# TensorE turns the identity into a free bank, 45 times and then 30 times, ahead of layer 1's first normalized rows

**Profiler page.** The page is one execution under the profiler, slowest core; times in us unless marked ns, Lnnn a source line. Parts: engine busy times, 40 slices in busy tenths (PEclk is TensorE's granted clock), DMA queues, the critical chain, the costliest instruction groups (busy, mean ns, idle before and its releaser), DMA issues.

```text
span 1283.4 us, 27171 instructions
## 1 busy us (share of the span) xinstructions
PE 1170.1 (91%) x10082; PEld 909.4 (71%) x10098; DVE 874.9 (68%) x1603; ACT 693.0 (54%) x1322; POOL 452.0 (35%) x587
## 2 busy tenths in 40 slices
PE   7999968999999979999899999579999999978887
PEld 4566546777777458888688888468888888745565
DVE  1441216899998484555456555469999999769997
ACT  2122317889887323234544444247777777666664
POOL 0100012233321117744400000356565564256674
PEclk9899988999999999999899999779999999999999
DMA  7333134445661014210233333211111100000011
GB/s 258 115 115 111 74 117 151 166 136 171 201 215 30 2 50 148 103 63 1 71 100 99 99 97 99 72 30 32 34 29 32 35 26 19 2 5 30 30 34 38
DMA packets 64334, 103.93 MB, mean 81 GB/s; under 512 B 9104, under 2 KB 47680, under 8 KB 63696
## 3 DMA queue, kind: packets, MB, share of 16 engines
q1 hardware_dynamic: 50800, 58.14, 13.7%
q0 software_dynamic: 13408, 44.05, 10.7%
HBM read 60.22 MB, written 41.94 MB: 80 GB/s over the span
## 4 chain that ended last, share of the span: by engine, by line
PE 70%; POOL 8%; issue 7%; ACT 6%; DVE 5%; DMA 2%; SPq 2%; POOLq 0%; ACTq 0%; DVEq 0%
PE banks L825 7%; PE banks L833 5%; PE banks L783 5%; PE banks L854 4%; PE banks L867 4%; PE banks L657 4%; PE banks L648 3%; PE banks L1003 3%; POOL fpq L604 3%; PE banks L1005 3%; PE banks L1004 3%; PE banks L842 2%; PE banks L680 2%; PE banks L934 2%; PE banks L933 2%
## 5 line engine op out<-in xcount | busy, mean ns | idle before, releaser
L1510 DVE TENSOR_REDUCE rmax<-banks 128x16 f32<-128x2048 f32 x64 | 146.6, 2291 | 58.3 <-PE banks L783 57.6
L825 PE MATMUL banks<-ident,prob 128*128 128x128 f32 x1024 | 139.0, 279 | 15.4 <-ACT prob L1153 11.8
L1153 ACT COPY prob<-banks 128x512 f32<-128x512 f32 x256 | 137.8, 592 | 18.9 <-PE banks L825 18.3
L1517 DVE TENSOR_TENSOR prob<-banks,rmax 128x2048 f32<-128x2048 f32 x64 | 146.4, 2287 | 1.1
L513 POOL DMA_INDIRECT yrow<-placed_y,place x64 | 63.3, 989 | 208.4 <-DMA placed_y<-ey 192.5
L1180 ACT ACTIVATE prob<-prob 128x2048 f32<-128x2048 f32 x64 | 122.7, 1917 | 19.0 <-DVE prob L1517 18.9
L825 PEld LDWEIGHTS banks<-ident,prob 128*128 128x128 f32 x1024 | 111.8, 141 | 29.4 <-ACT prob L1153 18.9
L560 POOL DMA_INDIRECT placed_x<-mxn,place x64 | 63.9, 998 | 46.2 <-DVE tile_expert L1692 27.0
L466 POOL DMA_INDIRECT record<-qkv_table,idx x32 | 30.5, 953 | 139.6 <-PE banks L854 126.1
L498 POOL TENSOR_SCALAR k_pair<-kv,minus_z,half_s 128x256 f32<-128x256 f32 x64 | 38.4, 606 | 112.2 <-DVE kv L1536 112.2
L783 PE MATMUL banks<-k_pair,qT 32*128 32x256 f32 x1024 | 73.1, 404 | 0.0
(11 more groups left out here) (232 smaller groups left out, 3026.9 us busy)
## 6 DMA issues: line engine op xcount, KB each, us to landing
placed_x<-zeros SPq DMA_DIRECT2D x8, 1152.0 KB
ex<-placed_x SPq DMA_DIRECT2D x72, 128.0 KB, 2.1
placed_y<-ey SPq DMA_DIRECT2D x72, 128.0 KB, 1.7
qkv_table<-trec SPq DMA_DIRECT2D x16, 512.0 KB, 2.6
w_sb<-in_w SPq DMA_DIRECT2D x10, 512.0 KB, 5.2
wst<-in_w_gu POOLq DMA_DIRECT2D x4, 1024.0 KB, 6.0
out<-resid SPq DMA_DIRECT2D x32, 128.0 KB, 1.7
w_sb<-in_w SPq DMA_DIRECT2D x10, 256.0 KB, 4.4
```

Source lines behind the costliest of these rows:

```text
L825: mm = pe.transpose(PS[:, 4 + r % 2, c * P:(c + 1) * P], prob[:, b, 4 * r + c, :], ident[:])
L1153: nc.scalar.copy(prob[:, b, 4 * r:4 * r + 4, :].rearrange("p a n -> p (a n)"), PS[:, 4 + r % 2, :]).then_inc(a["pT"], 1)
L1510: dve.tensor_reduce(rmax[:], sc, AX.X, ALU.max).then_inc(a["rmax"], 1)
L1517: dve.tensor_tensor(prob[:, b], sc, spread(rmax[:], P), ALU.subtract).then_inc(a["shifted"], 1)
```

**Old kernel.**

| what | us |
|---|---|
| median of 3 runs | 1286.0 (1284.66 to 1286.0) |
| the profiled execution's own time | 1285.41 |
| its span | 1283.4 |
| TensorE busy | 1170.1 (91% of the span) |
| VectorE busy | 874.9 (68%) |
| ScalarE busy | 693.0 (54%) |
| GpSimd busy | 452.0 (35%) |
| mean granted TensorE clock | 0.97 |

**Computes.**

```python
h = _L0_tok_ref(x, L0_tok_codebook, ...)                 # token table, gelu MLP
h = h + _L0_attn_ref(_layernorm(h), L0_attn_g_ln, ...)
h = h + _L0_ffn_ref(_layernorm(h), ...)                  # y + z: 8 experts, top 2, and 2 shared
h = h + _L1_attn_ref(_layernorm(h), ...)
h = h + _L1_ffn_ref(_layernorm(h), ...)

def _L1_attn_ref(hidden_states, ...):
    qkv = lora_linear(hidden_states, w_attn, b_attn, la_attn, lb_attn)
    q, k, v = jnp.split(qkv, 3, axis=2)
    k = fake_quant(k, kv_scale, kv_zero_point)
    v = fake_quant(v, kv_scale, kv_zero_point)
    scores = jnp.einsum('bhqd,bhkd->bhqk', q, k) / math.sqrt(HEAD_DIM)   # causal
    out = jnp.einsum('bhqk,bhkd->bhqd', softmax(scores), v)
    return lora_linear(out, w_proj, b_proj, la_proj, lb_proj)
```

**Patch.** After its wait for the last routed tile (T["y"]), TensorE issues 45 transposes of the identity into bank 3, waits until sequence 0's two gathers have landed, and issues 30 more. Nobody reads what they write. Bank 3 was last used by the routed tiles and is written next by the first scores.

```diff
                 else:
                     pe.wait_ge(T["y"], NT)
+                    keep_busy(45)
+                    pe.wait_ge(y_gathered[0], 2 * 16)
+                    keep_busy(30)
...
             attention(0)
+
+            def keep_busy(n):
+
+                for i in range(n):
+                    pe.transpose(PS[:, 3, 0:P], ident[:], ident[:])
```

**After the run.** The kernel needs nearly the same time, 0.32% less.

| | kernel before | changed kernel |
|---|---|---|
| median, us | 1285.01 (22 runs) | 1281.34 (22 runs) |
| lowest to highest, us | 1280.75 to 1286.87 | 1275.68 to 1284.67 |
| profiled execution, its span | 1285.41, 1283.4 | 1282.92, 1280.9 |

The ratio to the kernel before is 0.9968, with a 95% interval of 0.9957 to 0.9979. The kernel became faster by 0.32%, which is 4.1 us (0.0032 x 1285), between 2.7 and 5.5 us.

The account below looks back on a forecast made before the run. A chain of latencies was taken to set the time in the stretch where the change acts. Saving 1.95 us in the first sequence, about 2.8 us in all, gave 1283.3 us, range 1280.0 to 1286.6.

Parts of the forecast that it names:

- The first sequence: First sequence's transposes and projections, if the clock is back before 827.5: save 0.3 + 1.65 = 1.95 us.
- The clock falls again before the second projections: TensorE waits 1.5 us for copies in each sequence, so the clock falls again; second projections stay at half clock.
- full clock up to the first scores: If the clock stayed full from the first sequence up to the first scores: about 5.2 us saved in all.
- The second values and the first scores: Second sequence's values and first scores: an early return of the clock there brings the total to about 2.8 us.
- The fill costs little: Before the first xn, 75 transposes end at about 828 against 827.5: 0 to 0.8 us of delay.
- the slower case: Clock returns late, fill delays first transpose by about 1.5 us, clock falls in first projections: 1287.5 us; slower by over 0.2%, 0.11.

Follow-up runs that it names:

- second comparison: The changed kernel with no edit run again, and the 60 later-wait transposes without the 75, each against the kernel before: ratios 0.9965 and 0.9974.

**Why the prediction was right, and where it missed.**

**Main cause.** TensorE's clock fell to 1.2 GHz at about 815 us, among the last routed tiles, and stayed there through the gap of 11.75 us ahead of layer 1's first normalized rows xn (granted clock 0.50). The transposes, which do nothing else than keep TensorE busy, bring it back to 2.4 GHz by 822, ahead of the real work at 827.9. The first 16 projections took 2.05 us instead of 3.70. With the transposes taken out and only their wait kept, they took 3.78 us again and the ratio to the kernel before was 1.0008 (0.9997 to 1.0019) instead of 0.9968. The stretch from the end of the last routed result's copy to the fourth sequence's row maximum took 53.2 us instead of 56.2. Everything behind it took 411.0 us in either kernel, so what is gained here arrives at the end.

**The first sequence: right.** The forecast was 0.3 us from its transposition and 1.65 from its projections, 1.95 in all. From the start of xn to the first values it was 7.01 us before (826.85 to 833.86) and 5.04 after (827.39 to 832.43), 1.97 less: 0.31 up to the start of the projections and 1.66 from there. That the first values save nothing was read from one profile, where they ran at full clock; with the wait alone they took 2.05 us, at half.

**The clock falls again before the second projections: right.** These were forecast to stay at half clock, and took 3.68 us. With 60 more transposes in the chain's later waits the clock stayed at 2.4 GHz throughout, they took 2.05 us, and the ratio became 0.9950. The price put on full clock up to the first scores was 5.2 us; in that run the first row maximum came 14.8 us after the start of xn (820.96 to 835.74) instead of 19.4, which is 4.6 us. Part of the difference is a cost of that run itself: the five added transposes behind the second values held the scores up by 0.5 us (1.81 us from the start of the one to the start of the other, against 1.27 in the changed kernel). Up to the fourth row maximum it was 6.1 us.

**The second values and the first scores: too small by 1.3 us.** The forecast left some 0.85 us (2.8 minus 1.95) for an early return of the clock there. The first row maximum began 19.4 us after xn before (846.26 minus 826.85) and 15.3 us after (842.69 minus 827.39), 4.1 us less. Beyond the first 1.97 us, that is 2.1 us, because the second values (1.10 for 2.04 us) and the scores (1.09 for 1.77) both ran at full clock, and the second transposition as well. How much of that the transposes bring is not shown: with their wait alone and none of them, the second values (1.10 us) and the first scores (1.09) ran at full clock too, and the first values at half. Against that profile, whose first row maximum began 18.6 us after xn, the 75 save 3.3 us up to there.

**What came behind the first scores: missed.** The prediction stopped there. In the changed kernel the clock was at half again around 849 to 855, and the 16 transposes of the first probabilities took 3.62 us, where before two sets of eight with a wait of 0.24 between them took from 855.83 to 858.36, 2.5 us. From the first row maximum to the fourth it was 27.2 and 27.1 us in two profiles of the changed kernel, and 26.0 to 26.1 in the four of kernels without a gain (as before, with the wait alone, with 45 and with 30 transposes). That gave back 1.1 us; why the clock stayed low longer there is open. The gain of the stretch was 3.0 us, close to the 2.8 forecast because two errors of 1.3 and 1.1 us went against each other, which is luck.

**The fill costs little: right.** Forecast were 75 transposes up to about 828 and 0 to 0.8 us of delay; they ended at 827.47, 0.45 us before the transposition of xn began, with no delay. The forecast's own prices (0.23 us each for 5 us, 0.13 for the rest) add up to about 828.5; at full clock 45 transposes took 5.10 us, 0.113 each. The fear behind the slower case, a fill that delays xn, is real where the fill starts late: the 30 alone, all behind the wait, held xn's transposition up by 1.1 us and gave a ratio of 1.0000.

**The time.** Forecast were 1283.3 us and a range of 1280.0 to 1286.6; the median is 1281.34. Of these 2.0 us, 1.0 lies in the kernel before, whose median was 1286.0 over the 3 runs that the forecast started from and 1285.01 over 22. By the ratio the kernel gained 4.1 us (2.7 to 5.5), its two profiles show 3.0 and 3.1 us in the stretch against the profile of the kernel before, and 2.1 and 2.2 us against that of the kernel with the wait alone, whose clock pattern was another. The size in a single pair of profiles thus depends on the pattern, while the ratio averages over the patterns of many runs.

**Open.** The changed kernel's times spread more widely than before: 7 of its first 22 runs lie below 1278.5 us, where the kernel before had none. These seven had a mean granted clock of 0.981 to 0.984 over the span, the other fifteen 0.975 to 0.980. The median of the fifteen is 1282.15, 2.9 us below the kernel before, which is what the profiled stretch gained. The seven point to executions in which the clock is also held in the later waits, but no profile caught one. In the second comparison 6 of 9 runs lay below 1278.5 us, at 0.976 to 0.983, so the two groups are less clearly apart there. The 60 transposes in the later waits alone had the shorter stretch (51.2 against 53.15 us) and yet not the shorter median than the 75 in the same comparison (1279.19 against 1277.44 us); this isn't settled either.

**What to carry to other kernels.**

Where TensorE stands idle for some 10 us before a chain of dependent matmuls, look at the granted clock of the chain's first matmuls, and price it by the same instruction at both levels (here 3.70 against 2.05 us). Idle transposes into a free bank can buy that difference if they start as soon as the gap opens and last until shortly before the work arrives (idle times of 1.2 to 1.3 us in the fill and behind it did no harm): 75 gave 0.32%, while the 45 and the 30 of which they consist gave nothing measurable each. The waits inside the chain lose the clock again, so follow the clock to where TensorE is full, not only to the first matmul that it speeds up. Here 60 transposes in those waits alone shortened the stretch more than the 75 in the gap (to 51.2 against 53.2 us), and both together gave 0.50%. A single profile's pattern of the clock can differ in the next execution, so no term should rest on it alone.

**What the runs showed that was not expected.**

- The clock can fall while TensorE still works: in the kernel before it went down at about 815, when the last routed tiles kept TensorE busy for 1.30 us of 812 to 814 and 1.21 us of 814 to 816. In the second profile of the changed kernel the tiles left similar holes (1.30 us busy of 810 to 812, 0.97 of 812 to 814), and it held.
- The clock was lost in the chain without a long wait: in the changed kernel TensorE was never idle for more than 1.50 us between 828 and 836, and the granted clock from 836 to 838 was 0.50.
- Transposes of the identity alone bring the clock up: nothing else ran on TensorE from 816.79 us on, and the granted clock was 0.50 up to 821 and 1.00 from 822.
- A fall inside the gap cost nothing where the fill had undone it before the work arrived: with a mean granted clock of 0.77 or of 1.00 from 816 to 828 the stretch was 53.23 and 53.15 us.
- The part ahead of the change moved the whole by more than the change did. The last routed result came between 810.3 and 817.3 us in eight profiles of kernels that are alike up to there.
